# A four-layer transformer kernel: the third layer's expert rows gathered and added batch by batch inside the fourth layer's attention, and the context's keys and values made during the scatter

**Profile.** The page is one execution under the profiler, slowest core; times in us unless marked ns, Lnnn a source line. Parts: engine busy times, 40 slices in busy tenths (PEclk is TensorE's granted clock), DMA queues, the critical chain, the costliest instruction groups (busy, mean ns, idle before and its releaser), DMA issues.

```text
span 3063.3 us, 32462 instructions
## 1 busy us (share of the span) xinstructions
PE 2480.4 (81%) x11538; PEld 1646.6 (54%) x11538; DVE 1309.0 (43%) x2768; ACT 889.6 (29%) x1970; POOL 690.2 (23%) x767
## 2 busy tenths in 40 slices
PE   4888978879487619997489988989988667999995
PEld 2444644546346517775144555544555435888873
DVE  5555245553544421112475453465443542333324
ACT  0635235542242102221164422364422110111110
POOL 3421231222100040002301032110032054222236
PEclk7999989999698659998699999999988678999998
DMA  9000000000002032221000000000000033555533
GB/s 358 16 1 1 1 1 1 1 1 1 14 0 111 0 123 92 90 93 47 26 1 1 1 1 1 0 1 1 1 1 1 1 134 129 194 197 204 195 133 116
DMA packets 65152, 175.15 MB, mean 57 GB/s; under 512 B 6656, under 2 KB 45696, under 8 KB 56832
## 3 DMA queue, kind: packets, MB, share of 16 engines
q0 software_dynamic: 21504, 96.49, 9.1%
q1 hardware_dynamic: 43536, 77.18, 7.1%
HBM read 123.18 MB, written 50.46 MB: 57 GB/s over the span
## 4 chain that ended last, share of the span: by engine, by line
PE 62%; DVE 13%; issue 11%; POOL 9%; ACT 3%; DMA 1%; SPq 0%; DVEq 0%; POOLq 0%; ACTq 0%
PE PS L1943 8%; PE PS L553 6%; PE PS L953 5%; PE PS L944 5%; PE PS L1728 5%; PE PS L1742 5%; PE PS L1955 4%; PE PS L583 4%; PE PS L494 3%; PE PS L903 3%; PE PS L533 2%; POOL slots L2043 2%; POOL arena L2057 2%; PE PS L743 2%; DVE arena L657 2%
## 5 line engine op out<-in xcount | busy, mean ns | idle before, releaser
L614 ACT ACTIVATE arena<-PS,arena 128x512 f32<-128x512 f32 (+3 forms) x512 | 305.4, 605 | 215.4 <-DVE arena L657 201.7
L553 PE MATMUL PS<-arena 64*128 64x512 f32 (+3 forms) x1024 | 296.5, 566 | 53.4 <-ACT arena L614 42.6
L657 DVE TENSOR_REDUCE arena<-PS 128x1 f32<-128x512 f32 (+3 forms) x512 | 272.5, 581 | 33.5 <-PE PS L559 24.9
L274 POOL TENSOR_TENSOR arena<-arena 128x4 f32<-128x4 f32 x53 | 55.6, 1050 | 938.1 <-DVE arena L285 375.4
L1943 PE MATMUL PS<-arena 128*128 128x256 f32 (+1 forms) x1152 | 260.3, 382 | 0.9 <-DVE arena L1979 0.9
L1943 PEld LDWEIGHTS PS<-arena 128*128 128x128 f32 (+1 forms) x1152 | 210.1, 182 | 42.1 <-issue 1.3
L837 POOL TENSOR_TENSOR arena<-arena 128x512 f32<-128x512 f32 x144 | 118.2, 825 | 434.5 <-ACT arena L810 427.0
L553 PEld LDWEIGHTS PS<-arena 64*128 64x128 f32 x1024 | 102.4, 186 | 168.3 <-ACT arena L614 115.6
L583 PE MATMUL PS<-arena 128*128 128x128 f32 x1280 | 178.9, 289 | 15.5 <-ACT arena L614 15.5
L583 PEld LDWEIGHTS PS<-arena 128*128 128x128 f32 x1280 | 147.2, 148 | 68.9 <-ACT arena L614 50.1
L944 PE MATMUL PS<-arena 128*128 128x512 f32 x384 | 168.3, 594 | 3.1 <-ACT arena L961 3.1
(11 more groups left out here) (333 smaller groups left out, 3972.1 us busy)
## 6 DMA issues: line engine op xcount, KB each, us to landing
arena<-e SPq DMA_DIRECT2D x8, 2048.0 KB, 8.5
arena<-slots SPq DMA_DIRECT2D x56, 256.0 KB, 3.4
yslots<-arena POOLq DMA_DIRECT2D x56, 256.0 KB, 2.6
slots<-zeros SPq DMA_DIRECT2D x1, 12288.0 KB, 40.5
slots<-zeros SPq DMA_DIRECT2D x1, 5120.0 KB, 35.9
arena<-w3a SPq DMA_DIRECT2D x1, 4106.0 KB, 13.1
arena<-w3b SPq DMA_DIRECT2D x1, 3593.0 KB, 21.1
arena<-slots SPq DMA_DIRECT2D x8, 384.0 KB, 8.8
```

The source lines that it names most:

```text
L553: ins = nc.tensor.matmul(PS[:, hh, 0:w], q[:, t * P:(t + 1) * P], k[:, 0:w], start=True, stop=not cfg["causal"])
L614: nc.scalar.activation(PRB[m % 6][:, 0:w], PS[:, hh, 0:w], ACT.Exp, bias=nmax[:, m:m + 1], accum_out=rsum[:, col:col + 1]).then_inc(s["pro ...
L657: nc.vector.tensor_reduce(nmax[:, m:m + 1], PS[:, hh, 0:w], AX, ALU.max, negate=True).then_inc(s["nmax"], 1)
```

**Starting point.**

| what | value |
|---|---|
| median of 3 runs | 3064.89 us (3061.54 to 3069.56) |
| the profiled execution | 3065.05 us |
| its span, first to last instruction | 3063.3 us |
| busy share of the span | PE 81%, DVE 43%, ACT 29%, POOL 23% |
| mean granted TensorE clock | 0.898 of 2.4 GHz |
| 32 gathers of the third layer's rows (L1837) | 1432.55 to 1472.33 (starts) |
| first matmul of the fourth layer's attention (L302) | 1495.61 |

**Computes.**

```python
# third layer, feed-forward: 8 experts, each token goes to its best 2, capacity 640 rows an expert
x = x + tanh(g_ffn[2]) * moe2(layernorm(x))          # per token: p0*expert_a(x) + p1*expert_b(x)

# fourth layer, attention
x1 = ln(x, ln1_g, ln1_b)
x1 = x1 + mha(x1, x1, ..., causal=True)              # self attention, 16 heads of 32, with its own MLP
x1 = ln(x1, ln2_g, ln2_b)
x  = x + tanh(g_xattn[3]) * (x1 + mha(x1, ctx, ...)) # the keys and values come from ln(ctx) alone
# fourth layer, feed-forward: 16 experts, top 4, and two shared ones
```

**Change tried.** The gathers and the additions of the third layer's rows are split by batch. Batch 0's eight gathers and eight additions stand at the head of the fourth layer's attention; those of batches 1 to 3 are put inside it: GpSimd issues the eight gathers of batch 1 behind `scaled` of batch 0, those of batch 2 behind `scaled` of batch 1, those of batch 3 behind `third` of batch 0; VectorE adds batch 1 at n = 1 and batch 2 at n = 9 of batch 0's self attention, and batch 3 at n = 12 of batch 1's. The gathered rows go to other regions (`halves`, `early`, `pieces`), and so do the expert outputs (`ys`). The context's keys and values are made before the experts, right behind the routing: SP loads the context tokens as soon as the third layer's attention is done, and GpSimd's `pool_norm` for them stands between the 4th and the 5th of the 32 scatters.

```diff
@@ buffers and names
+        GATHERED2 = 2 * QT * 16
-        ys = [view("kv", "p (t c) -> p t c", KV3_OFF + g * GC, GT2[g] * C, c=C) for g in range(2)]
-        yk = [view("V", "p (t c) -> p t c", 0, NT * C, c=C),
-              view("qT", "p (t c) -> p t c", 0, NT * C, c=C)]
+        ys = [arena[:, end3 + g * GC:end3 + g * GC + GT2[g] * C].rearrange("p (t c) -> p t c", c=C) for g in range(2)]
+        pieces = ([region("rows", i * C, C) for i in range(6)] + [region("ctx", i * C, C) for i in range(2)])
+        halves = [region("PT", i * C, C) for i in range(2 * QT)]
+        early = [x1s[1][:, t, :] for t in range(QT)] + [xns[1][:, t, :] for t in range(QT)]
+
+        def gathered_row(b, k, t):
+            return (halves, early, pieces, pieces)[b][k * QT + t]
@@ dve_moe2, dve_combine2
             for g in range(2):
                 v.wait_ge(s[f"y{g}_stored"], E2 * 16)
+            v.memset(scratch(1), 0.0).then_inc(done, 1)
-        def dve_combine2(v):
-            for q in range(2):
-                v.wait_ge(s[f"gathered{q}"], NT * 16)
-                ...
+        def dve_combine2(v, b):
+            v.wait_ge(s3m[f"gathered{b}"], GATHERED2)
+            for k in range(2):
+                if k:
+                    v.wait_ge(s["first"], 2 * b + 1)
+                for t in range(QT):
+                    xt = X[:, b * QT + t, :]
+                    ins = nc.vector.scalar_tensor_tensor(out=xt, in0=gathered_row(b, k, t),
+                                                         scalar=wcomb[:, k * NT + b * QT + t:k * NT + b * QT + t + 1],
+                                                         in1=xt, op0=ALU.mult, op1=ALU.add)
+                ins.then_inc(s["first"], 1)
+            v.wait_ge(s["first"], 2 * b + 2)
@@ pool_scatter2, pool_moe2
             for k in range(2):
                 for t in range(NT):
+                    if k == 0 and t == QT:
+                        pool_norm(pool, N_CTX)
                     at_ = bass.IndirectOffsetOnAxis(ap=slot_of2[:, k * NT + t:k * NT + t + 1], axis=0)
@@
             pool.wait_ge(s["slots"], 2)
-            pool_norm(pool, N_CTX)
-            for q in range(2):
-                for k in range(2):
-                    for t in range(q * NT // 2, (q + 1) * NT // 2):
-                        ... (the 32 gathers)
+        def pool_gather2(pool, b):
+            if b == 3:
+                pool.wait_ge(s["first"], 2 * 2 + 2)
+            for k in range(2):
+                for t in range(QT):
+                    n = k * NT + b * QT + t
+                    at_ = bass.IndirectOffsetOnAxis(ap=row_of2[:, n:n + 1], axis=0)
+                    nc.gpsimd.indirect_dma_start(out=gathered_row(b, k, t), out_offset=None, in_=yslots2, in_offset=at_
+                                                 ).then_inc(s3m[f"gathered{b}"], 16)
@@ pe_context3, dve_context3: xn -> tok (region "more"), ctx3 -> region "more"
@@ pool_l3a
+            pool_gather2(pool, 0)
             pool_norm(pool, N3("ln1", 0))
             scaled("f0", 0, 0, tiles_of(x1s[0]), xns[0])
+            pool_gather2(pool, 1)
             for a in range(0, B, 2):
                 z = a + 1
                 biased(0, a, "a1li1b", "a1li3b")
                 pool_norm(pool, N3("ln1", z))
                 scaled("f0", 0, z, tiles_of(x1s[1]), xns[1])
+                if a == 0:
+                    pool_gather2(pool, 2)
                 biased(0, z, "a1li1b", "a1li3b")
                 third(0, a)
+                if a == 0:
+                    pool_gather2(pool, 3)
                 third(0, z)
@@ dve_l3a
             v.wait_ge(ld["rows"], 16)
+            dve_combine2(v, 0)
             first(0)
@@ beside_a
-                    if n == 2:
+                    if n == 1 and a == 0:
+                        dve_combine2(v, 1)
+                    elif n == 9 and a == 0:
+                        dve_combine2(v, 2)
+                    elif n == 2:
                         first(z)
@@ beside_z
-                    if n == 2:
+                    if n == 12 and a == 0:
+                        dve_combine2(v, 3)
+                    elif n == 2:
                         third(0, a)
@@ sync
+            sp.wait_ge(done, STAGE["l2a"])
+            sp.dma_start(ctok, ctx_in.rearrange("p (b c) -> p b c", b=B)).then_inc(ld["ctx3"], 16)
             sp.wait_ge(done, STAGE["route2"])
             sp_moe2(sp)
-            sp.dma_start(ctok, ctx_in.rearrange("p (b c) -> p b c", b=B)).then_inc(ld["ctx3"], 16)
@@ tensor
             pe.wait_ge(done, STAGE["route2"])
+            pe_context3(pe)
             pe_moe2(pe)
-            pe_context3(pe)
@@ vector
             base = dve_route2(v, base)
+            base = dve_context3(v, base)
             dve_moe2(v)
-            base = dve_context3(v, base)
-            dve_combine2(v)
             base = dve_l3a(v, base)
```

More of the change, by code:

```diff
@@ L1366, in program @@
         s2m = sems("l2moe", "masks rank_psum diff ediff slots scattered x0 x1 xT_psum xT copied y0_stored y1_stored "
-                   "gathered0 gathered1 first wa wb act_in hidden o_psum")
+                   "first wa wb act_in hidden o_psum")
         s3m = sems("l3moe", "sig index chosen rank_psum slots scattered x0 x1 x2 w0 w1 w2 xT_psum xT copied "
@@ L1831, in pool_moe2 @@
             pool.wait_ge(s["slots"], 2)
[L1832 to L1838 removed]
+        def pool_gather2(pool, b):
+            s = s2m
+            if b == 3:
[6 more added lines that the diff above has]
+                                                 ).then_inc(s3m[f"gathered{b}"], 16)
         def sp_shared3(sp):
@@ L2007, in dve_combine3 @@
             for q in range(B):
-                v.wait_ge(s[f"gathered{q}"], TOPK3 * QT * 16)
+                v.wait_ge(s[f"gathered{q}"], GATHERED2 + TOPK3 * QT * 16)
                 for k in range(TOPK3):
```

20 lines of the change are left out of this document (4 added, 16 removed).

**Effect.** Change in run time: -0.83%.

The changed kernel takes 3043.49 us (median of 5 runs, 3033.56 to 3047.44) against 3065.81 us for the kernel before beside it (3061.54 to 3070.28). The ratio is 0.9917 with a 95% interval of 0.9896 to 0.9938: faster by 0.83%, or 22 us. The forecast was 3039 us, faster.

What follows compares the result with a forecast made beforehand. GpSimd's issuing of 32 gathers was taken to set the stretch between experts and attention. 3065.05 - 36.5 (head) + 1.4 (norm) + 9.0 (additions) = 3038.95, so 3039 us; range 3034 to 3046, with rivals 3030 to 3048.

Steps and rivals of the forecast that it cites:

- The head: Start of the fourth layer's attention: batch 0 needs eight of 32 gathers, so its additions end 36.5 us earlier; bounds 34.1 to 37.0.
- The upper bound of the gain, 37.0: Head of the attention: the gain if GpSimd leaves its wait for the last store at once.
- The context part: Context's keys and values, moved behind the routing: covered by the scatter with 27 us to spare, so nothing charged.
- The 14.5 without the cover of the scatter: Context's keys and values behind the routing: the 14.5 us they would cost if the scatter did not cover them.
- The norm in the scatter: GpSimd's context norm between the scatters: charged 1.4 us (1.23 + 0.2), bounds 1.2 and 2.5.
- the 0.2 us: Scatter: extra issue time charged because a gather took 1.15 instead of 0.957 us while VectorE's norm instructions ran beside it.
- The additions: Batches 1 to 3, between VectorE's self attention steps: 3.0 us each, 9.0 in all, bounds 5 and 12.5.
- the price of 3.0: Self attention: cost in us of each batch's eight additions, taken near the 2.84 each of `first` and `first_end`.
- The new waits: Inside the attention: gathered rows of batches 1 to 3 land before VectorE asks; batch 2's tightest, 5 us to spare.
- the signs of a wrong prediction: VectorE waiting for gathers inside attention, groups of 28 us or more, lower clock beyond a group, first matmul not about 35 us earlier.
- the bound of 28 us: Self attention: four-step groups with additions taking 28 us or more would show the prediction wrong; 22.5 to 25 forecast.

Runs made afterwards that it cites:

- c5_gathers_first: Changed kernel with the 16 gathers of batches 1 and 2 right behind batch 0's, ahead of the attention's first norm, additions unmoved: 3051.79 us, ratio 0.9953 to the kernel before.
- c2_idle_places: Changed kernel with the additions of batches 1 to 3 where VectorE idled and five of batch 1's gathers behind batch 0's: 3022.82 us, ratio 0.9872 to the kernel before.
- c7_context_only: Changed kernel with all 32 gathers ahead of the norm and all 32 additions ahead of the attention, leaving only the context part: 3059.03 us, ratio 0.9972 to the kernel before.
- c6_double: Changed kernel with eight more additions, results unread, behind batch 3's at step 12 of batch 1's self attention: 3049.65 us, ratio 0.9934 to the kernel before.

**Why the prediction was right, point by point.**

- **Direction and size.** Faster was right. From the first scatter on the sum was -36.5 + 1.4 + 9.0 = -26.1 us, the profiles show -27.3, as near as two executions allow. The time of 3039 lies 4.5 us under the median; the changed kernel's start ahead of the scatter varies by more.
- **The head** was right in mechanism and size: 36.5 us predicted and measured up to the end of batch 0's additions. c5_gathers_first shows that it is GpSimd's issues, to 0.2 us. Details were off and cancelled: GpSimd starts 3.3 us behind the last store's issue (I took 1430.2 - 1427.06 = 3.1), the last gather lands 2.8 us behind its start (1452.36 - 1449.55) instead of 3.09, and eight additions take 3.38 us instead of 3.27. The upper bound of the gain, 37.0, should have been 37.1 to 37.2 by its own terms.
- **The context part** was right: no wait is released by it. Putting it back costs 1.05 us by the rows that the edit moves and 2 to 3 us up to the first tops in two profiles, not 14.5. The 14.5 without the cover of the scatter was too dear: eight gathers cover it too, with 0.44 us to spare. The prediction left it at nothing and put the norm's move under the start of the gathers.
- **The norm in the scatter** cost 1.1 us, below the 1.4 charged and just under its lower bound of 1.2. Of this, 0.13 us came from a longer issue of the scatter behind GpSimd's norm (1.09 us instead of 0.96). The Trainium skill, SBUF — State Buffer, section "SBUF: two separate sides", has GpSimd unable to write the descriptors while VectorE runs an operation in a 2-port mode; whether the norm's is one, no run here shows. The trace shows nothing of it: batch 1's first gather, behind another GpSimd instruction and with VectorE idle, takes 1.09 us too (1469.38). So the 0.2 us that the prediction read as a sign of it need not have been VectorE's.
- **The additions** are the term that was mis-sized. Against the kernel before, the two self attentions grew by 9.75 us, which is near the 9.0. But that agreement is partly luck: the kernel before had 96.7 and 96.6 us there at clocks of 0.96 and 0.93, and the changed kernel without additions has 98.1 and 93.7 at 0.95 and 0.98. Against itself without additions the changed kernel loses 11.3 us in the two stages, 3.75 a group, and 14.2 up to the end. What was wrong is the price of 3.0 read from `first` and `first_end`, as one price that holds for every place. Two groups at an unchanged mean clock cost about that (2.9 each, c5_gathers_first), but behind a group TensorE can also stand at the lower clock for longer, and the sum had no term for that. The row that the upper bound was read from shows how far this goes: the insertion of `third` and `summed`, 4.18 us in the kernel before, cost 1.7 in the changed one, where the clock stayed at 1.00. For the groups of additions the clock's share is argued from such pairs and not shown by itself: no run held the clock and added the pause, and what decides whether the clock falls stays open. The Trainium skill, TensorE: Matmul & The Clock Gate, section "HAM oscillation — how this bites in real kernels", has the slow start paid again behind each pause; the traces agree behind batch 2's group (0.50 from 1559 on) and do not behind `third` in the changed kernel (1.00), nor in c5_gathers_first, where a stage with two groups has the mean clock of 0.95 that it has with none.
- **The new waits** never came: batch 2's last gather is issued at 1540.40 and lands some 2.7 us later, 10 us ahead of its use at 1553.24 (5 forecast). Of the signs of a wrong prediction one came true: the four steps with batch 2's additions end at 1560.01, and the granted clock stays at the lower level until 1569. Its price was 1.9 us (22.53 instead of 20.67), within the range. The four steps with additions at n = 9 and n = 12 stayed under the bound of 28 us, batch 3's with 26.17 above the 22.5 to 25 forecast; the 28.1 us behind batch 1's additions hold `first` and `first_end`, for which that bound wasn't set.
- **What the forecast had not seen** is that the additions need not cost anything. VectorE idles 9.6 to 11 us before the projection's copies and the joins, and GpSimd 7.4 us behind batch 0's gathers; c2_idle_places takes all 24 additions there and 13.8 us off.

**What to carry to other kernels.**

Where an engine's list of DMA issues ends last, count the issues that the next stage does not need at once, and look on the same engine for idle stretches that hold them: here 24 issues of 1.25 us off the head were worth some 30 of its 36.5 us (an estimate; c7_context_only leaves 30.7). Work pushed between the steps of a loop that is tight on VectorE cost here about its length, less or more by what the clock did behind it; put where the engine waits for TensorE anyway, ahead of a projection's copies or a join, it cost at most 0.4 us. A price read off one insertion is that of one execution: look at the granted clock beside it before taking it for another place. Compare stages from a common mark: here ten us of run-to-run difference lay ahead of the stages that were changed.

**What the runs showed of the hardware that was not expected.**

**A VectorE addition is held by a GpSimd operation.** In c2_idle_places batch 1's eight additions took 5.33 us instead of 3.38. A short stretch of VectorE's timeline shows the first of them alone:

```profile
1462.73 2.43 DVE L1810 SCALAR_TENSOR_TENSOR arena<-arena 128x256 f32<-128x256 f32 x1 [1.96 <-DMA arena<-yslots,row_of]
```

and GpSimd's timeline what ran beside it:

```profile
1460.91 2.00 POOL L2265 TENSOR_TENSOR arena<-arena 128x1024 f32<-128x1024 f32 x1
1462.87 2.00 POOL L2266 TENSOR_TENSOR arena<-arena 128x1024 f32<-128x1024 f32 x1
```

The first addition lasts 2.43 us, to 1465.16, and GpSimd's operation ends at 1464.87; the other seven take their usual time. The addition began while the first GpSimd operation ran and ended 0.29 us behind the second. The Trainium skill, SBUF — State Buffer, section "SBUF: two separate sides", says that a VectorE operation with two SBUF inputs and a GpSimd operation that reads SBUF hold a shared port by turns, each for its whole length. This trace agrees: 2.0 us more for one addition than its usual 0.42.

**One kernel, two starts.** Two executions of the changed kernel differ by 9.56 us ahead of the scatter and by nothing behind it, to 0.01 us in 1947.00. What sets the start isn't shown.

**Equal work at other clocks.** Self attentions of batch 1 without additions took 93.7 (clock 0.98), 95.2 (0.95) and 96.6 us (0.93, the kernel before). With no instruction changed in it, a stage took up to 3 us more or less, at another clock. c6_double and the changed kernel have no differing instruction up to there at all, and their self attentions of batch 0 took 103.8 us (0.93) and 105.4 (0.90).
